# Sharing out row copies against table loads, mask order at the start and group order at the end, in an embedding-lookup MLP

### What does this kernel compute?

```python
ue = user_emb[user_ids]                       # (2048, 64), table of 125000 rows
ie = item_emb[item_ids]                       # (2048, 64), table of 125000 rows
se = jax.vmap(lambda t, idx: t[idx], in_axes=(0, 1), out_axes=1)(sparse_tables, sparse_features)
se = se.reshape(se.shape[0], -1)              # 26 tables of 12500 rows, (2048, 26 * 64)
concat = jnp.concatenate([ue, ie, se], axis=-1)
h = jax.nn.relu(concat @ W1 + b1)             # (2048, 128)
return jax.nn.sigmoid(h @ W2 + b2)            # (2048, 1)
```

### What was edited?

Three edits, no arithmetic changed. SP's 64 shares of row copies are set in proportion to the split position that the next load waits for: before, the share after load i went up to 64 * position // 67, with all that remained after load 34; now it goes up to 64 * position // 57, where 57 is the position belonging to load 34, so that nothing is left after load 34. At the start VectorE makes the masks of tiles 0, 1 and 2 one after the other, ahead of the first two low parts. The groups left after the last scanned tile are sorted by whether they are single tiles, then by whether they need the last scanned tile, then by the gather time. How field 21 is divided (three tiles scanned, 13 copied) is the same in both kernels.

```diff
-    load_beside = [split_beside.get(i - LOADS, 0) for i in range(tables * SLICES)] + [len(scan)]
+    load_beside = [split_beside.get(i - LOADS, 0) for i in range(tables * SLICES)]
...
-    ready.sort(key=lambda r: (r[0], r[1]))
+    ready.sort(key=lambda r: (r[2][2] == 1, r[1] == len(scan), r[0]))
...
-                    end = shares * load_beside[i + 1] // len(scan)
+                    end = shares * load_beside[min(i + 1, tables * SLICES - 1)] // load_beside[-1]
                     for n in range(done, end):
                         row_copies(sp, mybir.EngineType.SP, n * SP_ROWS, SP_ROWS)
                     done = end
...
             masks(0)
+            masks(1)
+            masks(2)
             low_part(0, 0)
-            masks(1)
             low_part(0, 1)
-            masks(2)
             low_part(1, 0)
             masks(3)
             low_part(1, 1)
```

### Where does the old version spend its time?

One profiled execution on the slowest core, in us unless ns is written; L12 is line 12 of the kernel. 1 busy time (PEld: TensorE's weight loads), 2 busy tenths in 40 slices (PEclk: granted clock), 3 DMA queues, 4 the chain that ended last, 5 costly groups with the idle time before them and its releaser, 6 DMA issues.

```text
span 499.1 us, 9739 instructions
## 1 busy us (share of the span) xinstructions
PE 479.9 (96%) x2325; PEld 415.9 (83%) x2325; DVE 305.1 (61%) x357; ACT 103.7 (21%) x176; POOL 349.1 (70%) x373
## 2 busy tenths in 40 slices
PE   2999999999999999999999999999999999999876
PEld 1988888888888888888888888888888888888655
DVE  5859666658656566567566666567566566657300
ACT  4702211123001212113001212212011122221211
POOL 5777777777777777777777777777777777777100
PEclk9999999999999999999999999999999999999965
DMA  7973434444522444433433433346334434337400
GB/s 186 215 169 29 65 27 67 64 66 65 102 29 29 64 66 64 66 65 59 72 29 27 66 64 66 64 67 101 29 28 66 63 36 58 30 27 25 14 2 1
DMA packets 23887, 30.39 MB, mean 61 GB/s; under 512 B 11403, under 2 KB 13477, under 8 KB 23830
## 3 DMA queue, kind: packets, MB, share of 16 engines
q0 software_dynamic: 11776, 12.08, 30.1%
q1 hardware_dynamic: 10460, 17.29, 12.8%
q10 hardware_dynamic: 1594, 0.39, 0.5%
HBM read 29.71 MB, written 0.01 MB: 60 GB/s over the span
## 4 chain that ended last, share of the span: by engine, by line
PE 83%; ACTq 6%; issue 4%; DVE 3%; ACT 2%; DMA 1%; SPq 0%; DVEq 0%
PE pick_ps L628 64%; PE h_ps L707 10%; ACTq L314 5%; PE xt_ps L686 4%; PE h_ps L628 2%; PE spread_ps L716 1%; ACTq L308 1%; DMA table<-L_rec_sparse_tables_dram 1%; ACT xt_ps L564 1%; DVE low L397 1%; DVE picked L418 1%; PE spread_ps L622 1%; ACT high L553 1%; DVE mask L406 1%; ACT xt L572 0%
## 5 line engine op out<-in xcount | busy, mean ns | idle before, releaser
L358 POOL DMA_INDIRECT x<-L_rec_sparse_tables_dram,field_rows x320 | 302.1, 944 | 97.7 <-issue 97.4
L628 PE MATMUL pick_ps<-high,mask 128*128 128x448 f32 x910 | 337.6, 372 | 3.1 <-ACT high L553 2.1
L628 PE MATMUL pick_ps<-low,mask 128*128 128x448 f32 x910 | 332.7, 366 | 0.0
L418 DVE TENSOR_TENSOR picked<-pick_ps,one_hot 128x448 f32<-128x448 f32 x130 | 121.5, 943 | 128.9 <-PE pick_ps L628 128.1
L628 PEld LDWEIGHTS pick_ps<-high,mask 128*128 128x128 f32 x910 | 171.4, 188 | 17.8 <-ACT high L553 2.3
L628 PEld LDWEIGHTS pick_ps<-low,mask 128*128 128x128 f32 x910 | 171.5, 188 | 12.5
L572 ACT COPY xt<-xt_ps 128x512 f32<-128x512 f32 (+1 forms) x56 | 32.2, 575 | 325.5 <-PE xt_ps L686 210.6
L426 DVE TENSOR_REDUCE x_kept<-picked 128x64 f32<-128x896 f32 x67 | 72.5, 1085 | 2.1
L406 DVE TENSOR_TENSOR mask<-spread_ps,held 128x896 fp32r<-128x896 f32 x66 | 71.3, 1081 | 0.0
L707 PE MATMUL h_ps<-xt,w 128*128 128x512 f32 (+1 forms) x116 | 62.8, 625 | 0.0
L397 DVE TENSOR_TENSOR low<-xt_ps,high 128x448 fp32r<-128x448 f32 x65 | 40.3, 620 | 30.6 <-ACT xt_ps L564 30.6
(11 more groups left out here) (53 smaller groups left out, 84.0 us busy)
## 6 DMA issues: line engine op xcount, KB each, us to landing
x_kept<-L_rec_sparse_tables_dram SPq DMA_DIRECT2D x1024, 0.2 KB
table<-L_rec_sparse_tables_dram SPq DMA_DIRECT2D x35, 392.0 KB
x_kept<-L_rec_sparse_tables_dram ACTq DMA_DIRECT2D x640, 0.2 KB
x<-L_rec_sparse_tables_dram,field_rows POOLq DMA_INDIRECT x320, 3.4
table<-L_rec_sparse_tables_dram SPq DMA_DIRECT2D x20, 52.5 KB
w<-in_L_rec_W_dram SPq DMA_DIRECT2D x1, 896.0 KB, 8.8
table<-L_rec_sparse_tables_dram SPq DMA_DIRECT2D x15, 56.0 KB
x<-in_L_rec_user_emb_dram,pair_rows POOLq DMA_INDIRECT x16
```

The source lines that it names most:

```text
L358: nc.gpsimd.indirect_dma_start(out=to, out_offset=None, in_=source, in_offset=bass.IndirectOffsetOnAxis(ap=rows, axis=0), element_offset=o ...
L418: nc.vector.tensor_tensor(picked[n % 2][:, :, s].rearrange("p e s -> p s e"), banks_of(n)[k][:, :half].rearrange("p (s e) -> p s e", e=emb ...
L628: return nc.tensor.matmul(banks_of(n)[b][:, :half], mask[n % MASKS][:, k, :], part[i % PARTS][:, b * half:(b + 1) * half], start=(k == 0 a ...
```

### How long did it take before?

| what | before |
|---|---|
| time, median of 3 | 502.53 us |
| the profiled execution: its time | 500.91 us |
| the profiled execution: its span | 499.1 us |
| TensorE matmul busy | 479.9 us, 96% |
| VectorE busy | 305.1 us, 61% |
| ScalarE busy | 103.7 us, 21% |
| GpSimd busy | 349.1 us, 70% |
| share of TensorE in the chain that ended last | 83% |
| row copies issued by SP / by ScalarE's queue | 1024 / 640 |

### Faster or slower?

Slower: a run takes 5.1% more time than it did.

The kernel after took 527.54 us (median of 4, 525.62 to 529.84) against 502.29 us for the kernel before (median of 4): a ratio of 1.051, 95% interval 1.0457 to 1.0564, so 25 us slower. Its profiled execution has a span of 525.0 us.

What follows compares the result with a forecast made beforehand. TensorE set the end through the scan, with SP's full queue beside it without slack; after the change the end hangs on SP. 502.53 + 30 - 4.70 - about 2 + about 1 was given as about 526; predicted 525 us, range 514 to 533.

Steps and rivals of the forecast that it cites:

- SP never waits, its queue is full.: SP's queue near load 34: copies run 398.07 to 409.75, the load follows 0.05 us later, 160 more copies run to 476.73.
- Load 34 is issued at about 474.: SP's queue: ten shares (160 copies, 64.45 us) now stand ahead of load 34, issued at about 474.3 instead of 409.80.
- TensorE goes on at about 481, 30 us late.: Tile 64's first half: TensorE passes the last slice at about 481 instead of 451, with 4 us landing and 2.5 us preparation.
- The earlier stalls overlap with the last.: Earlier slice loads move too, load 33 by nine shares, about 57 us, but their stalls overlap with the one at tile 64.
- The 4.70 us wait for the last copies disappears, and the clock falls less: 6.7 us back, 1 us for the cold clock after the stall.: TensorE after the scan: 4.70 us wait goes, about 2 us saved without that pause; about 1 us cold clock after the stall.
- The sum.: Whole kernel: 502.53 + 30, less 4.70, less about 2, plus about 1, given as about 526 us.
- The opening gains 2 to 3 us, and it is swallowed.: Start: third mask two low parts earlier, TensorE through the first slice 2 to 3 us sooner; swallowed because the end hangs on SP.
- The new order of the left groups is worth under 1 us: Groups left after the scan: their new order was put at under 1 us.
- SP issues faster when its copies are spread out: Strongest counter-case, SP's queue: load 34 lands before tile 64, both gains stand, about 496 us; faster by over 0.5% had chance 0.06.

### Why was the prediction right?

The forecast was 525 us, with a range of 514 to 533; the kernel after took 527.54 us.

Main cause. The queue in which SP (SyncE) issues DMAs was full from its first row copy to its last, before and after, and the change moved ten more shares of row copies (160 copies) in front of the last slice load. That load was issued at 478.05 us instead of 409.80, and TensorE, which needs its slice for the first tile of the fifth table (tile 64), passed that point at 484.19 instead of 450.75, 33.4 us late. What came after took 7.5 us less, 40.81 us instead of 48.35 (525.0 - 484.19 and 499.1 - 450.75), hence 25.9 us more in the spans; the medians are 25.25 us apart (527.54 and 502.29). The new sharing rule alone gave 526.46 us against 502.49; the kernel after without it 502.55 us; the kernel after with only the last two loads put ahead of the last 80 copies 513.49 us.

- "SP never waits, its queue is full." Right, and the whole forecast rests on it. It is read from two rows that touch: copies that end at 409.75 and a load that begins at 409.80, although that load has a condition to wait for. After the change 70% of the chain that ended last is SP. Between copies and the load behind them SP stood still for 1.4 us in all. When it had two tiles fewer to copy, these gaps came to 26.3 us, and the kernel with the change took 489.87 us, without a stall for a slice.
- "Load 34 is issued at about 474." It was 478.05, 3.8 us later. The queue began 0.36 us later (33.99 against 33.63), and SP took 3.4 us longer for the same issues: the copies 394.4 us instead of 392.3, the loads between them 21.1 instead of 20.1, the rest in gaps. The forecast had taken these as fixed.
- "TensorE goes on at about 481, 30 us late." It was 484.19 and 33.4 us, by the late issue; from issue to TensorE it was 6.1 us where 6.5 had been estimated.
- "The earlier stalls overlap with the last." Right: there were stalls of 5.04 us at tile 32 and 14.84 us at tile 48 as well. They are no addition, since the end hangs on SP. (Load 33, forecast about 57 us late, was 61 us late: 457.04 instead of 395.89.) But they matter once the last is cured: with the last 80 copies moved behind the last two loads the kernel took 513.49 us, not 502, with 19.8 us of stalls left. The sum of the three stalls, 30.8 us, is not the loss either: against them stand the 4.70 us of waiting at the end, which went, and the 2.56 us by which the opening was earlier.
- "The 4.70 us wait for the last copies disappears, and the clock falls less: 6.7 us back, 1 us for the cold clock after the stall." Right in kind, and small in both terms of the clock: 5.7 us net had been forecast, and it was 7.5 us. After the stall ten matmuls started 0.37 to 0.54 us apart instead of 0.20, which cost about 1.9 us where 1 had been put. Against that, what is left of the 7.5 us is about 4.7 (7.5 - 4.70 + 1.9) where 2 had been put, and it fits with the clock: behind this point TensorE spent 22.2 us at a granted clock of 0.50 in the kernel before (476.9 to 499.1, the first 1.0 of them still waiting), and 13.5 us in the kernel after (4.0 us behind the stall, 9.5 us at the end).
- The sum. Its terms (502.53 + 30 - 4.70 - 2 + 1) make 526.8 and not the 526 written beside them, and the 525 given at the end lies 1.8 us below them, for no reason stated. The closeness is in part luck: the stall was 3.4 us longer than forecast and 1.8 us more came back behind it, so that half of the error cancelled.
- "The opening gains 2 to 3 us, and it is swallowed." Both right: 2.56 us behind the first three tiles, of which 0.51 came from the first slice and not from the masks, and the rule alone, without the new masks, reached tile 64 at 484.03 against 484.19. The forecast named the wait for the third mask, 0.41 us; the longer one was for the second mask, 1.06 us. With the old rule and the new masks the time was 502.55 us, the same as before: there SP's last copies swallow the gain, and TensorE waited 12.05 us for them instead of 4.70 (in that execution SP also ended 3.89 us later, and one group was moved behind the wait).
- "The new order of the left groups is worth under 1 us": not contradicted, and not measured alone. Together with the masks it moved the time by 0.06 us under the old sharing rule (502.55 against 502.49), and under the new one the kernel with both took 527.54 us against 526.46 without, ranges overlapping.
- "SP issues faster when its copies are spread out": did not happen. 32 copies take 11.6 to 12.3 us before and 11.6 to 12.2 us after.

The Trainium skill ("DMA: Bandwidth & Descriptors", section "Issuing engines are not separate DMA queues") says that starting DMAs from several engines saves only the time the sequencer takes to initiate them, "which is usually small relative to the DMA itself". Here the trace shows a case outside this "usually": with 1024 copies of 256 bytes on one engine that time, 0.39 us each with the reading of addresses between them (394.4 us for all in the kernel after), is what sets the end. The same page ("Latency and other measured facts") gives about 0.6 us as the least for one register load from memory; the traces agree, with more values taking longer: SP's load of 16 addresses took 1.23 us (15% of the chain after) and ScalarE's of 8 took 0.73 us, medians of 64 and 80.

### What carries over to other kernels?

Before moving work within a queue that issues DMAs, look whether the queue ever waits: if each transfer that has a condition starts right behind the one in front of it, the queue is the limit, and whatever is moved ahead of a load delays that load by its full issue time. In such a queue, as far as was tried here, put the loads that an engine waits for first and small copies that are needed only at the end last: moving only the last two loads ahead of 80 copies gave 14 of the 25 us back (527.54 to 513.49). Or take work off it: two tiles of copies moved to another engine's gathers were worth 11 us in the kernel before (502.32 to 491.22), while the earlier masks and the new order were worth nothing as long as the queue was full (502.55 against 502.49).

### What did the runs show that was not expected?

- The kernel before was itself bound by SP: TensorE is 96% busy there, and still with two tiles less on SP it is 11 us faster (491.22 us), more than the 4.70 us of waiting that its trace shows. In the profiled executions the rest lies behind the scan, and it goes with the clock: from the first transpose of the groups left behind the scan on it took 28.7 us before (470.38 to 499.1), 4.70 of them waiting, with a granted clock of 0.69 from 475 to 480 and 0.50 from 480 to 495; with six tiles it took 16.6 us (470.88 to 487.5) at 1.00 up to 484.5. That is 7.4 us beside the wait, in the fastest execution of that kernel.
- Where TensorE's clock falls to half near the end varies between kernels. In the kernel after it was still 1.00 from 507 to 513 us, with TensorE busy for 3.00 and then 2.16 of 3 us, 0.92 in the next 3 us and 0.50 behind that; in the kernel before with six tiles it stayed at 1.00 through stretches with 2.24 and 1.93 busy us of 3. From the first transpose of the left groups to the end it took 20.6 us (467.25 to 487.9) mostly at half clock and 16.6 us at the full one, with the same work in another order of groups (with six tiles on SP, all three edits first, none second): about 4 us, more than the 3.6 us by which the first of these had ended its scan earlier. Whether the order or chance decides it stays open.
